# Products that look up the slots' shares, moved ahead of the first slot in place of unread products

## What was changed

The 22 share products take the place of `hold(18)`, ahead of the first slot's turn, and are taken out of the first slot's body. VectorE spreads the shares before it copies the first slot's up weights, instead of after. The 14 unread products ahead of the row numbers stay.

```diff
             hold(14)
             per_slot(pid[:, 0:W], lambda m, ki: token_col[0:m, ki, :], ids_found, [(spread, 1), (spread, 2)])
 
-            hold(18)
+            per_slot(pshare[:, 0:2 * W], lambda m, ki: share_col[0:m, :, ki, :], shares_found,
+                     [(shares_spread, 1), (shares_spread, 1)])
...
                 if prev is None:
                     turn_rows(t)
                 go_up(t)
-                if prev is None:
-                    per_slot(pshare[:, 0:2 * W], lambda m, ki: share_col[0:m, :, ki, :], shares_found,
-                             [(shares_spread, 1), (shares_spread, 1)])
                 if not is_last(t):
                     turn_rows(after(t))
...
                 if prev is None:
                     e, own_side = expert_of(dve, t)
+                    spread_shares()
                     copy_up(dve, dve.tensor_copy, 0, UP_CUT, up_dve, t, e, own_side)
-                    spread_shares()
                     copy_down(t, e, own_side)
```

## The program it belongs to

```python
gate_logits = xf @ gate_w.T
weights, indices = jax.lax.top_k(gate_logits, TOP_K)
weights = jax.nn.softmax(weights, axis=-1)
combine = jnp.zeros((N, E)).at[jnp.arange(N)[:, None], indices].add(weights)
for e in range(E):
    h = jax.nn.silu(xf @ w1[e].T) * (xf @ w3[e].T)
    out = out + combine[:, e:e + 1] * (h @ w2[e].T)
```

## Where the time went without the edit

| What | Value |
|---|---|
| time, median of 3 runs | 2036.11 us (2034.4 to 2036.34) |
| profiled execution, its own time | 2032.23 us |
| profiled execution, span | 2030.3 us |
| PE busy | 1775.8 us, 87% of the span |
| DVE busy | 1420.1 us, 70% |
| ACT busy | 1093.0 us, 54% |
| POOL busy | 583.8 us, 29% |
| mean granted TensorE clock | 0.928 of full speed |

### Its profile

One profiled execution on the slowest core, in us unless ns is written; L12 is line 12 of the kernel. 1 busy time (PEld: TensorE's weight loads), 2 busy tenths in 40 slices (PEclk: granted clock), 3 DMA queues, 4 the chain that ended last, 5 costly groups with the idle time before them and its releaser, 6 DMA issues. The chain is left out here.

```text
span 2030.3 us, 38825 instructions
## 1 busy us (share of the span) xinstructions
PE 1775.8 (87%) x13118; PEld 1665.3 (82%) x13118; DVE 1420.1 (70%) x2654; ACT 1093.0 (54%) x1814; POOL 583.8 (29%) x364
## 2 busy tenths in 40 slices
PE   6898697999993749699999999999996778599997
PEld 4696597999993636699999988999994578599997
DVE  5564666788886475899999986555553399565664
ACT  2332333698891314577677755666663243356664
POOL 0110211355440000233242302444420045134552
PEclk9898897899996879899999998999997899699999
DMA  1220224477621310100000023444212121334432
GB/s 56 82 75 19 72 86 134 129 226 251 184 34 42 121 69 0 50 30 17 27 28 15 15 74 135 149 150 130 46 21 52 34 72 57 135 97 127 129 78 47
DMA packets 54234, 167.25 MB, mean 82 GB/s; under 512 B 7264, under 2 KB 34272, under 8 KB 46528
## 3 DMA queue, kind: packets, MB, share of 16 engines
q1 hardware_dynamic: 30128, 134.94, 19.1%
q0 software_dynamic: 18240, 24.92, 7.2%
q10 hardware_dynamic: 5776, 6.24, 0.9%
HBM read 144.18 MB, written 23.28 MB: 82 GB/s over the span
## 5 line engine op out<-in xcount | busy, mean ns | idle before, releaser
L1648 PE MATMUL mix_pup<-mix_rows_t,mix_up 128*128 128x128 f32 x4432 | 514.0, 276 | 2.8 <-ACT mix_rows_t L1709 2.8
L1648 PEld LDWEIGHTS mix_pup<-mix_rows_t,mix_up 128*128 128x128 f32 x4432 | 506.3, 193 | 4.2 <-ACT mix_rows_t L1709 4.2
L1961 DVE TENSOR_TENSOR mix_down<-mix_w_down,mix_down 128x2048 fp32r<-128x2048 f32 (+1 forms) x95 | 202.4, 2130 | 160.9 <-ACT mix_down L1744 159.5
L2034 POOL DMA_INDIRECT slot_out<-mix_y,mix_ids x95 | 155.4, 1636 | 400.0 <-ACT mix_y L1718 272.4
L2025 POOL DMA_INDIRECT mix_rows<-slot_rows,mix_ids x95 | 209.6, 2206 | 177.7 <-DMA slot_rows<-mix_xn 75.3
L77 PE MATMUL mix_pout<-mix_down,mix_h_t 128*128 128x256 f32 x702 | 206.2, 294 | 2.7 <-ACT mix_y L1718 1.5
L79 PE MATMUL mix_pout<-mix_down,mix_h_t 128*128 128x256 f32 x702 | 198.3, 282 | 0.0
L78 PE MATMUL mix_pout<-mix_down,mix_h_t 128*128 128x256 f32 x702 | 198.2, 282 | 0.0
L1075 ACT CAST heads_att_t<-heads_turned 128x512 fp32r<-128x512 f32 (+1 forms) x352 | 132.2, 462 | 107.8 <-PE heads_turned L1023 107.8
L1565 ACT COPY mix_up<-mix_w_up 128x1800 f32 (+2 forms) x95 | 160.5, 1689 | 35.1 <-issue 34.3
L1744 ACT CAST mix_down<-mix_w_down 128x2048 fp32r (+1 forms) x95 | 167.5, 1763 | 12.2 <-PE mix_pout L79 12.2
(11 more groups left out here) (343 smaller groups left out, 3848.3 us busy)
## 6 DMA issues: line engine op xcount, KB each, us to landing
mix_w_down<-in_w_down SPq DMA_DIRECT2D x24, 1024.0 KB
mix_w_up<-in_w_up SPq DMA_DIRECT2D x16, 1028.0 KB, 5.1
mix_w_up<-in_w_up SPq DMA_DIRECT2D x8, 2048.0 KB, 7.9
att_adj<-in_adj_rows SPq DMA_DIRECT2D x22, 704.0 KB, 4.0
mix_w_up<-in_w_up SPq DMA_DIRECT2D x8, 1536.0 KB, 6.3
spread_adj<-in_adj_t SPq DMA_DIRECT2D x11, 704.0 KB, 4.1
heads_mask<-in_adj_rows SPq DMA_DIRECT2D x11, 704.0 KB, 4.0
gat_adj<-in_adj_t SPq DMA_DIRECT2D x11, 704.0 KB, 4.2
```

Of the source, the lines that this page charges most:

```text
L1648: ins = pe.matmul(pup[b][k][:, (m - m0) * P:(m - m0 + 1) * P], up[u][:, w:w + P], rows_t[u][:, c, :], start=(c == 0), stop=(c == DC - 1))
L1961: dve.tensor_tensor(low[:, :].unsqueeze(1), weights.down[:, bass.ds(own_side, 1), 0:KH * D], high[:, :].bitcast(F32).unsqueeze(1), ALU.sub ...
L2034: pool.indirect_dma_start(out=acc[:, :], out_offset=bass.IndirectOffsetOnAxis(ap=ids[:, j:j + 1], axis=0), in_=y[u][:, :], in_offset=None, ...
```

## A guess before measuring

TensorE was taken to bound the stretch around the first slot in each mixture. Turns 4.1 us later less 2.62 saved lose about 1.5 us per mixture, 4.5 in all; with possible slower up products, 6 us: 2042 us, range 2036.5 to 2049.

## On the chip

About level: a run takes 0.42% more time than it did.

| | before | after |
|---|---|---|
| median | 2035.78 us (6 runs, 2034.4 to 2036.34) | 2042.8 us (6 runs, 2040.53 to 2045.31) |
| profiled execution, its own time / span | 2032.23 / 2030.3 us | 2042.92 / 2041.0 us |
| mean granted TensorE clock | 0.928 | 0.922 |

The ratio is 1.0042, with a 95% interval of 1.0031 to 1.0053: the kernel became slower, by 6 to 11 us on this interval; the medians lie 7.0 us apart. The profiled executions lie further apart, 10.7 us; that of before was 3.6 us under its own median.

The account below looks back on a forecast made before the run.

Parts of the forecast that it names:

- TensorE idles until the shares are spread: Ahead of the share products, last mixture: TensorE has nothing to do from 1782.8 to about 1787.7 while VectorE spreads the shares.
- The share products run at the low clock: Ahead of the first turn: the share products begin at low clock; at 0.50, 22 such products took 4.88 us.
- The first turn comes 4.1 us later: First slot: share products end near 1792.6 in the last mixture, so its turn comes 4.1 us later than before.
- Taking the share products out from between the first and second slots: Gap between first and second slots' products: 2.62 us saved in each of three mixtures, 7.9 us at most.
- The first slot's up products may also begin at the low clock: First slot's 48 products, 5.62 us at full clock: a low-clock start would cost another 1 or 2 us per mixture.
- the clock rises inside the share products: Share products ahead of the first turn: a clock rising within them would give back about 1.5 us per mixture.
- the 6 us forecast: Whole kernel: the total loss the prediction took over all three mixtures, 6 us.
- The way to the other side: Wait before share products: clock stays high, 0.8 us per mixture gained, about 2034 us; faster by over 0.2% given 0.07.

## Afterwards

### Why the prediction was right

The change made the kernel slower, 2042.8 us beside 2035.78, because TensorE came out of the wait that the change left empty at its low clock. In the last mixture TensorE stood still for 4.5 us until VectorE had spread the shares; the granted clock was 1.00 (2.4 GHz) before that wait and 0.50 (1.2 GHz) behind it. In the kernel before the clock fell to 0.50 at the same place, with TensorE busy, but the 18 unread products brought it back to 1.00 ahead of the first turn (the products that transpose the first slot's rows). Without them, the 22 share products took 4.90 us instead of 2.62, and the first slot's up products 7.58 us instead of 5.62. With 13 unread products put back into that wait, and nothing else altered, the kernel took 2031.9 us, a ratio to the kernel before of 0.9986 where the change has 1.0042: about 11 us of 2,035 between the two. In that run the clock was at 1.00 in the share products, and they took 2.6 us. It leaves the order of the work as the change has it, so the low clock behind the empty wait is shown as the cause.

On the clock gate the Trainium skill's page "TensorE: Matmul & The Clock Gate", section "Part 1: The HAM clock gate", says that the slow clock is the resting state and activity releases it. The trace agrees in part: the clock was 0.50 at the end of the empty wait and rose again during work, but not in the share products, which kept TensorE busy for 4.7 us at 0.50; it was at 1.00 only late in the first slot's up products, from 1804.5 us in the last mixture.

Point by point:

- *TensorE idles until the shares are spread, for 4.9 us.* Right: 4.5 us in the last two mixtures, 5.5 in the first. The stretch that the unread products had filled was about as long (5.3 to 6.0 us), so the wait by itself cost next to nothing; only the work after it did.
- *The share products run at the low clock, 4.88 us, read off 22 like products at 0.50.* Right: 4.90 to 4.91 us in all three mixtures. A row of the same kind of product at the same clock was a better price than any scaling.
- *The first turn comes 4.1 us later.* Right on average: 4.8, 3.2 and 3.8 us in the three mixtures, counted from the end of the products that find the row numbers.
- *Taking the share products out from between the first and second slots saves 2.62 us per mixture.* Nearly right: in the last mixture the gap from the end of the first slot's up products to the second's fell from 3.1 to 0.7 us, 2.4 us; in the others 2.4 and 2.2 us.
- *The first slot's up products may also begin at the low clock, 1 or 2 us per mixture.* Right in kind, and certain rather than possible: 2.6, 1.6 and 2.0 us.
- *Or the clock rises inside the share products, which gives 1.5 us back.* It didn't, in any mixture.

So the terms that came true add up to more than the 6 us forecast: 4.5 as forecast for the later turns less the work saved behind them, and 6.2 for the up products, about 11. The traces bear this out: from the row numbers' end to the second slot's up products the three mixtures together take 11.9 us longer.

What the forecast left out, and what brought the outcome near it, stands one slot further on. In the first two mixtures the kernel before ran part of the second slot's up products at the low clock too (5.45 and 9.04 us beside 3.84 and 7.41 in the changed kernel), so that 3.2 us come back and 8.7 us are left by the third slot. That agrees with the ratio, whose 0.42% is 8.5 us. The 6 us lay between the two ways that the clock could go, and it met the medians' 7.0 us partly by luck. The remaining 2.0 us of the 10.7 between the profiled executions lie where nothing was changed; the kernel before ran between 2031.3 and 2038.2 us over 25 runs, so one execution of each is a coarse measure.

The way to the other side that the prediction named was a clock that stays high through the wait, for a gain of about 2 us. It didn't stay high in the empty wait; with the wait refilled it was back in time, and the kernel took 2031.9 us beside 2034.4 for the kernel before. There the change's idea bears out, if barely: the interval, 0.9976 to 0.9996, lies under 1. In the traces the gain of 2.5 us shows only by the third slot's up products (71.2 us over the three mixtures beside 73.8 before): up to the second slot's nothing is gained (46.2 beside 45.6), and then the second slots' up products run at full clock, 3.84, 7.41 and 5.62 us, where the kernel before took 5.45, 9.04 and 5.62. By one trace of each kernel, then, the gain depends on where the clock falls a second time.

Two other causes are ruled out or sized. VectorE's new order alone, shares before the weight copy, changed nothing: 2034.2 us beside 2034.4. Taking the 18 unread products out of the kernel before, with the share products left behind the first slot, changed nothing either (2035.2 us): the first turn came 0.3 to 1.9 us sooner, when the gather landed, and the first slot's up products were longer by 1.9 to 2.5 us, as they began at the low clock. Those unread products were no loss and no gain that the runs could tell; the change lost by putting work that depends on VectorE into their place: the wait stayed, and what had filled it was gone.

### What to carry to other kernels

Useful work replaces filler on TensorE only if its inputs are ready when the filler would start; otherwise the filler's other service, a high clock, is lost, and the price falls on the work behind the wait as well as on the moved work. Follow the clock some slots past the place of the change: here a quarter of the loss came back in the slot after. Read the granted clock of the stretch ahead of a move, price the moved work by a row of its own kind at the clock it will find, and keep enough filler to cover the wait that remains. Before counting filler as useful, compare it with simply starting the real work sooner: here the two came out equal within the spread of the runs.

### What the runs showed of the hardware that was not expected

TensorE was busy for 4.71 of 4.71 us with share products at a granted clock of 0.50, and the clock was still 0.50 behind them, in all three mixtures of the changed kernel; it rose only 3 to 5 us into the up products. The reverse was seen too: the clock fell with TensorE busy all but half a microsecond. In the second mixture of the kernel with the refilled wait, it was 1.00 in the share products and fell right after them and the turn, so that the up products took 8.99 us instead of 7.41; windows:

```profile
1235.80:1238.30 2.50, 2.50 (x26) 2.50 (x24) 2.50 (x2) 0.00 (x0) 2.19 (x2) 1.00 0.25 80
1238.30:1239.20 0.90, 0.43 (x5) 0.20 (x4) 0.90 (x2) 0.38 (x1) 0.90 (x1) 0.95 0.03 9
1239.20:1241.00 1.80, 1.80 (x8) 1.80 (x9) 0.68 (x1) 0.92 (x1) 1.50 (x2) 0.50 0.17 48
```

In that kernel's other two mixtures the clock stayed high over the same sequence. The kernel before lost it in the same way behind the share products of its first two mixtures and not of its last, and so did the run with VectorE's new order alone; without the unread products it fell in the last mixture alone (0.56, then 0.50, second slot 7.25 us). That is six of the twelve places where share products ran at 1.00. So a high clock at the start of a run of such products doesn't settle what follows it, and what decides it isn't shown.
